# A linear-attention layer with a ternary ffn on one core: compact denominators, two other PSUM banks, and a new order of VectorE, GpSimd and ScalarE around the chunks

## The diff under test

The denominators are summed with a selector of 8 parts of 32 columns (`den_sel`), so that 128 rows of 128 columns hold what 128 rows of 512 held with every row eight times; the copy, the reciprocal and the store follow that shape. The last Hadamard product goes to the bank `ps_t`, the keys' transposes to four banks of `ps_r`, and the waits before them change accordingly. On VectorE two tokens' tiles are quantised before the first mask and two after it, and the layer norm's statistics are split; on GpSimd the block state of the next chunk comes ahead of the ffn's scaling, and the low half of y behind it, the residual behind the Hadamard steps; on ScalarE the high half of y comes behind the ffn's copy.

```diff
+DEN_PARTS = HEAD_DIM // HPB
+DEN_COLS = GROUP // DEN_PARTS
...
-        den = sb("den", [P, GROUP], F32)
+        den_sel = sb("den_sel", [P, DEN_PARTS * HEAD_DIM], F32)
+        den = sb("den", [P, DEN_COLS], F32)
...
-        ps_tern, ps_k = [ps_t[:], ps_p[3]], [ps_t[:], ps_p[1]]
+        ps_tern, ps_k = [ps_t[:], ps_p[3]], [ps_p[1], ps_p[2], ps_p[3], ps_p[0]]
...
-        ps_v, ps_u = [ps_p[2], ps_p[3], ps_y[0][:], ps_y[1][:]], [ps_o, ps_p[0]]
+        ps_v, ps_u = [ps_p[2], ps_p[3], ps_y[0][:], ps_y[1][:]], [ps_o, ps_p[0], ps_o, ps_t]
...
-                sp.dma_start(den_rows, den[0:P:DEN_REP, :]).then_inc(inv_stored, 16)
+                sp.dma_start(den_rows.rearrange("r (s n) -> (r s) n", s=DEN_PARTS), den[:]).then_inc(inv_stored, 16)
...
+                first_col = h * DEN_PARTS
+                pool.memset(den_sel[rows, first_col:first_col + (DEN_PARTS - 1) * (HEAD_DIM + 1) + 1:HEAD_DIM + 1],
+                            1.0).then_inc(sel_ready, 1)
...
                 if not first:
                     add_residual(i - 1, TILES - 1)
-                last_butterfly(i, 0)
-                last_butterfly(i, 1)
-                residual(i, 0)
-                residual(i, 1)
-                last_butterfly(i, 2)
-                residual(i, 2)
-                residual(i, 3)
-
-                def y_low(j):
...
-                for j in range(TILES):
+                def block_state(j):
 
                     pool.wait_ge(s_ready, 5 * i + j + 1)
...
-                    if j == 0:
-                        last_butterfly(i, TILES - 1)
-                    if j:
-                        y_low(j - 1)
+
+                block_state(0)
+                for t in range(TILES):
+                    last_butterfly(i, t)
+                for t in range(TILES):
+                    residual(i, t)
...
+                for j in range(TILES):
+                    if j < TILES - 1:
+                        block_state(j + 1)
                     if j == 2 and not last:
                         layer_norm_rstd(i + 1)
...
                     pool.wait_ge(ffn_drained, TILES * i + j + 1)
                     pool.tensor_tensor(ffn[:, j % 2, :], ffn[:, j % 2, :], ws_row[:], ALU.mult).then_inc(ffn_ready, 1)
+                    if j:
+                        y_low(j - 1)
                     if j > 1:
                         add_residual(i, j - 2)
...
-                act.activation(den[:], ps_y[1][:], ACT.Identity, bias=eps_scaled[:, 0:1]).then_inc(den_ready, 1)
+                act.activation(den[:], ps_y[1][:, 0:DEN_COLS], ACT.Identity, bias=eps_scaled[:, 0:1]).then_inc(den_ready, 1)
                 hadamard_odd(2)
                 keys_by_token(1)
+                hadamard_odd(3)
                 keys_by_token(2)
-                hadamard_odd(3)
                 keys_by_token(3)
                 values(2)
...
-                    if j:
-                        y_high(j - 1)
 
                     act.wait_ge(ffn_full, TILES * i + j + 1)
...
                     act.activation(ffn[:, j % 2, :], ps_o[:], ACT.Copy,
                                    scale=tok_scale[:, j:j + 1]).then_inc(ffn_drained, 1)
+                    if j:
+                        y_high(j - 1)
...
-                for t in range(TILES):
-                    butterfly(t)
-                    if t == 2:
-                        quantise(0)
-                    if t == 1:
-                        dve.wait_ge(den_ready, i + 1)
-                        dve.reciprocal(den[:], den[:]).then_inc(inv_ready, 1)
+                butterfly(0)
+                butterfly(1)
+                dve.wait_ge(den_ready, i + 1)
+                dve.reciprocal(den[:], den[:]).then_inc(inv_ready, 1)
+                butterfly(2)
+                butterfly(3)
+                quantise(0)
+                quantise(1)
...
-                for j in range(TILES):
-                    for m in range(KC):
-                        mask_scores(j, m)
-                    if j >= 2:
-                        add_projections(i, j - 2)
-                    if j:
-                        divide(j - 1)
-                    if j == TILES - 1 and not last:
-                        low_part(i + 1, 0)
-                        low_part(i + 1, 1)
-                    if j == 2 and not last:
-                        dve.wait_ge(ln_stats, 10 * (i + 1) + TILES)
+                def add_state(j):
                     dve.wait_ge(kv_full, TILES * i + j + 1)
...
+                for j in range(TILES):
+                    for m in range(KC):
+                        mask_scores(j, m)
+                    if j == 0:
+                        quantise(2)
+                    if j >= 2:
+                        add_projections(i, j - 2)
+                    if j:
+                        divide(j - 1)
+                    if j == 2 and not last:
+                        layer_norm_stats(i + 1, 2)
+                        layer_norm_stats(i + 1, 3)
+                        dve.wait_ge(ln_stats, 10 * (i + 1) + TILES)
+                    if j == TILES - 1 and not last:
+                        low_part(i + 1, 0)
+                        low_part(i + 1, 1)
+                    add_state(j)
+                    if j == 0:
+                        quantise(3)
+                    if j == 1 and not last:
+                        layer_norm_stats(i + 1, 0)
+                        layer_norm_stats(i + 1, 1)
                     if j == 2 and not last:
                         layer_norm_variance(i + 1)
-                    if j < TILES - 1:
-                        quantise(j + 1)
-                    if j == 1 and not last:
-                        for t in range(TILES):
-                            layer_norm_stats(i + 1, t)
                 divide(TILES - 1)
...
-                    for m in range(KC):
-                        mm = pe.matmul(ps_y[1][m * HEAD_DIM:(m + 1) * HEAD_DIM, :], head_block[:, 0:P:HPB],
-                                       qz[:, m, :], start=True, stop=True, skip_group_check=True)
+                    for part in range(DEN_PARTS):
+                        for m in range(KC):
+                            mm = pe.matmul(ps_y[1][m * HEAD_DIM:(m + 1) * HEAD_DIM, 0:DEN_COLS],
+                                           den_sel[:, part * HEAD_DIM:(part + 1) * HEAD_DIM],
+                                           qz[:, m, part * DEN_COLS:(part + 1) * DEN_COLS],
+                                           start=(part == 0), stop=(part == DEN_PARTS - 1), skip_group_check=True)
                     mm.then_inc(den_full, 1)
...
                     if j == 0:
                         pe.wait_ge(k_ready, KC * (i + 1))
-                        wait(pe, s_ready, 5 * i)
-                        wait(pe, qt_ready, TILES * i)
...
-                    elif j == 1:
                         pe.wait_ge(q_parts, 3 * (KC * i + 3) + 2)
+                    elif j == 3:
+                        pe.wait_ge(u_pairs, 2 * (TILES * i + 2))
                     else:
-                        pe.wait_ge(ktok_ready, TILES * i + j - 1)
+                        pe.wait_ge(v_ready, TILES * i + j)
...
+                    elif t == 2:
+                        pe.wait_ge(u_pairs, 2 * (TILES * i + 1))
                     else:
-                        pe.wait_ge(u_pairs, 2 * (TILES * i + t - 1))
+                        wait(pe, s_ready, 5 * i)
+                        wait(pe, qt_ready, TILES * i)
...
                 hadamard(2)
                 transpose_k(1)
+                hadamard(3)
                 transpose_k(2)
-                hadamard(3)
                 transpose_k(3)
                 project_v(2)
```

More of the change, by code:

```diff
@@ L120, in layer_kernel @@
         qz = z_cum
-        DEN_REP = HEAD_DIM // HPB
-        den = sb("den", [P, GROUP], F32)
+        den_sel = sb("den_sel", [P, DEN_PARTS * HEAD_DIM], F32)
+        den = sb("den", [P, DEN_COLS], F32)
         den_rows = nc.dram_tensor("den_rows", (KC * HPB, GROUP), F32, kind="Internal").ap()
@@ L173, in layer_kernel @@
         const_pool, const_dve = sem("const_pool"), sem("const_dve")
+        sel_ready = sem("sel_ready")
         w_abs_done, w_max_done, w_scales = sem("w_abs_done"), sem("w_max_done"), sem("w_scales")
@@ L283, in _ @@
             pool.memset(head_block[:], 0.0).then_inc(const_pool, 1)
+            pool.memset(den_sel[:], 0.0).then_inc(sel_ready, 1)
             pool.memset(minus_half[:], -0.5).then_inc(const_pool, 1)
@@ L291, in _ @@
                 pool.memset(head_block[rows, rows], 1.0).then_inc(const_pool, 1)
+                pool.wait_ge(sel_ready, 1 + h)
+                first_col = h * DEN_PARTS
+                pool.memset(den_sel[rows, first_col:first_col + (DEN_PARTS - 1) * (HEAD_DIM + 1) + 1:HEAD_DIM + 1],
+                            1.0).then_inc(sel_ready, 1)
             pool.wait_ge(const_pool, 5 + HPB)
+            pool.wait_ge(sel_ready, 1 + HPB)
             pool.affine_select(out=causal[:], in_=ones[:], compare_op=ALU.is_ge, fill=0.0, base=0,
```

(62 more changed lines are left out.)

## The program it belongs to

```python
x = L0_attn_x                                   # (8, 2048, 512) f32
xn = _layernorm(x, axis=-1)
# attention, per head and chunk
phi_q = jax.nn.elu(split_heads(xn @ Wq.T)) + 1.0
phi_k = jax.nn.elu(split_heads(xn @ Wk.T)) + 1.0
vh = split_heads(xn @ Wv.T)
kv = jnp.einsum('bhncd,bhnce->bhnde', phi_k, vh)   # S_prev, Z_prev: sums over earlier chunks
A = jnp.where(mask, jnp.einsum('bhncd,bhnsd->bhncs', phi_q, phi_k), 0.0)
num = jnp.einsum('bhncs,bhnse->bhnce', A, vh) + jnp.einsum('bhncd,bhnde->bhnce', phi_q, S_prev)
den = A.sum(-1) + jnp.einsum('bhncd,bhnd->bhnc', phi_q, Z_prev) + EPS
attn = merge_heads(num / den[..., None]) @ Wp.T + bp
# ffn
xh = xn @ H                                     # Hadamard 512
scale = jnp.clip(jnp.max(jnp.abs(xh), axis=-1, keepdims=True), 1e-05) / 7
xq = jnp.clip(jnp.round(xh / scale), -8, 7) * scale
out = x + attn + jnp.einsum('bsi,oi->bso', xq, ternary(weight))
```

## Baseline

| | |
|---|---|
| time, median of 3 runs | 2453.53 us (2452.34 to 2454.9) |
| the profiled execution | 2455.78 us, span 2454.1 us |
| granted TensorE clock, mean | 0.987 |
| TensorE busy | 2187.7 us, 89% of the span |
| VectorE busy | 1672.3 us, 68% |
| ScalarE busy | 1093.7 us, 45% |
| GpSimd busy | 1059.0 us, 43% |
| the denominators' matmuls, all | 35.0 us, 1.09 us in a group |

### Profiler output for the unedited kernel

One profiled execution on the slowest core, in us unless ns is written; L12 is line 12 of the kernel. 1 busy time (PEld: TensorE's weight loads), 2 busy tenths in 40 slices (PEclk: granted clock), 3 DMA queues, 4 the chain that ended last, 5 costly groups with the idle time before them and its releaser, 6 DMA issues. The chain is left out here.

```text
span 2454.1 us, 58728 instructions
## 1 busy us (share of the span) xinstructions
PE 2187.7 (89%) x22866; PEld 1263.3 (51%) x22866; DVE 1672.3 (68%) x3146; ACT 1093.7 (45%) x1847; POOL 1059.0 (43%) x989
## 2 busy tenths in 40 slices
PE   5889998899988899888999889998889998899987
PEld 3555555555555555555555555555555455555554
DVE  7666666666667766767666677666676666676675
ACT  4444444444444444444444444444444443444442
POOL 3534345434345343454443453434544435534344
PEclk8999999999999999999999999999999999999999
DMA  2111011111011110111110111101111011111011
GB/s 108 36 53 52 18 44 42 52 52 35 33 35 52 52 52 17 43 43 52 52 35 34 35 52 52 52 17 35 52 52 52 29 40 35 52 52 52 17 35 53
DMA packets 56201, 107.65 MB, mean 44 GB/s; under 512 B 3696, under 2 KB 3824, under 8 KB 56176
## 3 DMA queue, kind: packets, MB, share of 16 engines
q1 hardware_dynamic: 56176, 107.30, 14.5%
HBM read 72.68 MB, written 34.60 MB: 44 GB/s over the span
## 5 line engine op out<-in xcount | busy, mean ns | idle before, releaser
L324 POOL TENSOR_TENSOR xb<-both,xb 128x512 f32<-128x512 f32 x128 | 176.6, 1380 | 529.5 <-DVE both L531 529.3
L674 DVE TENSOR_TENSOR a_sb<-ps_r,causal 128x512 f32<-128x512 f32 x512 | 317.0, 680 | 53.1 <-PE ps_r L882 53.1
L435 ACT ACTIVATE phi_e<-ps_r,g_neg 128x512 f32<-128x512 f32 x256 | 175.9, 687 | 370.4 <-PE ps_r L766 370.4
L319 POOL TENSOR_TENSOR u_round<-u_pair 128x256 f32<-128x256 f32 x256 | 180.4, 726 | 356.1 <-DVE u_pair L639 356.1
L358 POOL TENSOR_TENSOR y_lo<-y_sb,y_hi 128x512 f16<-128x512 f32 x128 | 148.5, 1160 | 360.5 <-ACT y_hi L484 360.5
L882 PE MATMUL ps_r<-phi_q,phi_k 32*128 32x128 f32 x4096 | 161.9, 298 | 76.2 <-DVE u_pair L639 76.2
L611 DVE SCALAR_TENSOR_TENSOR phi_k<-phi_e,phi_scale,phi_z 128x512 f32<-128x512 f32 x128 | 96.5, 754 | 187.3 <-ACT phi_e L440 187.3
L380 POOL TENSOR_TENSOR ffn<-ffn,ws_row 128x512 f32<-128x512 f32 x128 | 169.2, 1322 | 104.6 <-ACT ffn L501 101.3
L437 ACT ACTIVATE phi_z<-ps_r,phi_scale,g_qk 128x512 f32<-128x512 f32 x256 | 197.4, 771 | 0.0
L484 ACT ACTIVATE y_hi<-y_sb 128x512 f16<-128x512 f32 x128 | 80.7, 631 | 261.1 <-DVE y_sb L685 261.1
L766 PE MATMUL ps_r<-xt_hi,wk_hi 128*128 128x512 f16 x512 | 194.6, 380 | 2.0 <-DVE wp_lo L582 2.0
(11 more groups left out here) (186 smaller groups left out, 4869.7 us busy)
## 6 DMA issues: line engine op xcount, KB each, us to landing
x_in<-in_L_attn_x_dram SPq DMA_DIRECT2D x32, 1024.0 KB, 6.7
z_cum<-den_rows SPq DMA_DIRECT2D x128, 256.0 KB, 4.9
out_dram<-xb SPq DMA_DIRECT2D x32, 1024.0 KB, 4.3
phi_q<-in_L_attn_Wq_dram SPq DMA_DIRECT2D x1, 1024.0 KB, 7.5
phi_k<-in_L_attn_Wk_dram SPq DMA_DIRECT2D x1, 1024.0 KB, 9.7
z_cum<-in_L_attn_Wv_dram SPq DMA_DIRECT2D x1, 1024.0 KB, 11.8
v_tok<-in_L_attn_Wp_dram SPq DMA_DIRECT2D x1, 1024.0 KB, 13.7
a_sb<-in_L_ffn_weight_dram SPq DMA_DIRECT2D x1, 1024.0 KB, 14.4
```

The lines of the kernel that those rows point to most:

```text
L319: pool.tensor_tensor(u_round[:, t, half * (E // 2):(half + 1) * (E // 2)].rearrange("p (b n) -> p b n", b=2), u_pair[:, t % 2, 0, :, :], u ...
L324: pool.tensor_tensor(xb[:, t, :], both[:, 0, :], xb[:, t, :], ALU.add).then_inc(o_ready, 1)
L435: act.activation(phi_e[:, m % 2, :], ps_p[m % 2], ACT.Relu, scale=g_neg[:, w:w + 1]).then_inc(parts, 1)
L674: dve.tensor_tensor(a_sb[:, m, :].rearrange("p (h n) -> p h n", h=HPB), ps_r[:, :, m * CHUNK:(m + 1) * CHUNK], causal[:, :].unsqueeze(1).b ...
```

## Expected

TensorE was taken to bound the kernel, busy for 2188 of 2454 us. Per group -7.2 + 2.8 + 3.4 + 0.25, about -0.75 us, over 32 groups -24 us, gave 2430 us, between 2375 and 2478.

## On the chip

The edit cost 4.0% of the run time.

The changed kernel takes 2551.97 us (median, 2549.61 to 2556.34), the kernel before 2454.22 us measured beside it: a ratio of 1.040, 95% interval 1.038 to 1.042. It is slower by 98 us, where 24 us less were forecast.

What follows compares the result with a forecast made beforehand.

Steps and rivals of the forecast that it cites:

- four kinds of old waits: TensorE's waits inside the 32 groups, 7.2 us a group: three should vanish, the one for block states (31 us) shrink.
- two new ones of 2.8 and 3.4 us: TensorE, before projecting out in chunks 2 and 3: waits for GpSimd's low half of y, 2.8 and 3.4 us.
- the terms for waiting: TensorE's waits per group: 7.2 us of old ones go, 2.8 and 3.4 us of new ones come.
- The denominators: On TensorE, 1.09 us a group before: as 32 short products, an estimated 0.25 us longer.
- The reciprocal: On VectorE, ahead of the last Hadamard pair: 3.35 us for 512 columns, about 0.85 us with a quarter.
- The rival that the prediction named: Late projections delay VectorE's next state sum and so y's next half: 1.5 us more, near 2478 us; chance of slower 0.27.

## Looking back

### Why the prediction was wrong

**The main cause.** On GpSimd the change puts the low half of y behind the next block state and the ffn scaling, and in the last of a group's four chunks behind the layer norm's power as well. TensorE therefore stood still for 2.67 us in the third chunk and about 3.5 us in the fourth, before an output projection, and came back at half its clock: a projection then took up to 5.1 us in place of 2.6. Over the run, 533 slowed matmuls cost 112 us, more than the whole loss of 98 us. With only the low half of y moved ahead of the layer norm's power and the ffn scaling, and all else of the change kept, the kernel took 2340 us in place of 2552 (one run); with it first of all in the loop, 2347 us. The unchanged kernel takes 2454 us.

**Where the time would stand still was forecast rightly.** The prediction had four kinds of old waits (for the last Hadamard pair, the quantised tokens, the summed outputs and the block states, 7.2 us a group) vanish, and two new ones of 2.8 and 3.4 us come, from the durations of GpSimd's three instructions laid end to end behind VectorE's state sum. In the trace of the changed kernel the old ones are gone and the new ones are 2.67 and 3.4 to 3.6 us. TensorE's idle time fell by 19 us, where the terms for waiting amounted to 1.0 us a group, 32 us in all; most of the difference is a new wait of 0.17 us for the masked scores, twice a group and 11.0 us in all, for which the sum had no term.

**The step that failed: work after a wait was taken to last as long as before.** The sum counted waits and added nothing to what TensorE does after them; it left out the granted clock. Here two long waits, 6.2 us a group, cost more than some seven shorter ones of 7.2 us. When TensorE was given matmuls of no use during these two waits, which left the projection as late, the projections ran at a clock of 1.00 and took 2.6 us, and the kernel took 2485 us in place of 2552. So the idle time before them, and not their operands or their bank, made them slow. That run still holds 34 us of a new wait at 29 turns of the loop, which came with the added instructions.

**The page before held the sign.** Its granted clock was 0.987 on average, and the first chunk's scores, which waited 2.38 us for the last Hadamard pair, had two durations. Two groups of the kernel before, the same instructions behind the same wait:

```profile
157.30 2.09 PE L882 MATMUL ps_r<-phi_q,phi_k 32*128 32x128 f32 x32 [2.38 <-DVE u_pair L639]
```

```profile
1134.73 1.17 PE L882 MATMUL ps_r<-phi_q,phi_k 32*128 32x128 f32 x32 [2.38 <-DVE u_pair L639]
```

In the first the granted clock is 0.51, in the second 1.00; 13 of the 32 groups are of the slow kind. The prediction went by the timeline of one group, a fast one, and by the total of the wait. The loss was also already larger than the waits said: 0.9 us in each of those 13 groups.

The Trainium skill describes this in "TensorE: Matmul & The Clock Gate", section "HAM oscillation — how this bites in real kernels": in a loop whose bursts of matmuls are split by waits, there for transfers, the clock can fall anew in every turn, so that each burst starts slow. The trace agrees, with waits for GpSimd in place of transfers: granted clock 0.50 in the projections after the waits, and 1.00 with the waits filled.

**The denominators** were taken to cost 0.25 us more a group as 32 short products. They took 1.10 us against 1.09; that term was wrong, no row stood behind it, and it was too small to matter. The reciprocal was priced for a quarter of the columns, 0.85 us; the change leaves an eighth, and it took 0.55 us. The wait behind it, for the last Hadamard pair, is gone.

**The rival that the prediction named**, a slower kernel because late halves delay VectorE's next state sum and so the next half, had the right place and the wrong reason. VectorE did wait for the late projection, 5.5 us in one group; but TensorE's waits came out no longer than forecast. The rival had 1.5 us of waiting more a group, 2478 us in all; what came was 119 us of busy time.

**What remains of the change is a gain.** The run with only the low half moved ahead of the layer norm's power and the ffn scaling keeps the compact denominators, the banks, and the orders of VectorE and ScalarE, and takes 2340 us, 114 us less than before. Nearly all of it is waiting: TensorE is idle for 153 us in place of 266 and busy for 2186 in place of 2188. How the gain splits among the parts of the change was not measured.

### What to carry to other kernels

Add up not only how long the busiest engine will wait but in how many pieces: before merging short waits of TensorE into a long one, look in the trace for the same instructions with two durations, and at the granted clock beside them. When an operation is moved back in one engine's queue, check what now stands ahead of it, how long that takes and what it waits for; here a 1.2 us subtraction whose input was ready at 1190.42 us of one trace started at 1192.47, behind two other operations. And compare busy time as well as idle time between two traces: the same matmuls with more busy time point to the clock. The Trainium skill, "Trainium Kernel Development and Optimization", section "Performance Expectations", warns that matmul busy time is a bad metric of how near a kernel is to its limit, since matmuls are pipelined; here the clock is one more reason: 2307 us busy in the slower kernel, 2186 us in the fastest, for the same matmuls.

### What was not expected of the hardware

- Waits of the same length did not have the same price. After 2.38 us of idle time the scores ran at half clock in 13 of 32 groups; after waits of 2.24 us, in the run with the low half first of all in GpSimd's loop, the ffn product did in 11 of 31; after waits of 2.49 us or more in the changed kernel, between 6 and 12 of the projection's 12 matmuls were slow in all but four cases. After waits of 0.4 to 1.6 us the clock was 1.00 every time, in all five traces.
- 64 matmul records of 64 columns, into 32 rows each, took 1.10 us where 8 records of 512 columns took 1.09: cutting the denominators into short pieces was free on TensorE.
- 106 matmuls added to the loop's body came with a wait of 1.0 to 1.5 us at 29 of its turns, without a releaser in the profile, and with 282 packets of instructions moved in the run, in place of 19.
